# The last network of an FNO kernel with float32r fc1, a ring of seven PSUM banks, and the next image's loads on GpSimd's queue

## What was changed

- fc1 takes float32r operands. Each unit is split into a part rounded to float32r (`high`) and the rest. For one block of pixels a stack holds in each strip 10 rows of the high part, 10 of the rest and 10 of the high part again; VectorE makes it by a shuffle of 32 partitions, SyncE's queue overwrites the middle 10 rows by four transfers, and a copy on VectorE rounds the stack into place. The weights `f1w` hold high, high and low parts, so one matmul gives the sum of three products. There are 32 stacks per image, in 4 slots.
- fc1's tiles (512 per image) go around PSUM banks 0 to 6 in groups of 4 and 3; ScalarE takes one group per instruction. The sums of fc2 of a whole unit stay in bank 7, and VectorE adds once per unit instead of once per batch.
- In the last Fourier layer ScalarE copies all four banks of the first six units and three of the other five; VectorE copied two of each before.
- The 50 loads of the next image are issued by GpSimd's queue, each after a given Silu group, instead of SyncE's.
- The weights of blocks, and their store and reload, are gone; the sums of the first modes move to bank 6 with another order; the places of the next image's statistics among the batches move.

The diff, cut to its core:

```diff
+        s_stack = [sem(f"stack{n}_loaded") for n in range(4)]; s_round = sem("stack_rounded"); s_shuffled = sem("stack_shuffled")
...
-        HEAD_MM2, HEAD_X1, HEAD_OUT, HEAD_FO = 2, 2, 1, 2
...
+        TILES = 4 * FFP
+        GROUPS = [(7 * (q // 2) + 4 * (q % 2), 3 + (q + 1) % 2) for q in range(2 * TILES // 7 + 1)]
+        GROUPS = [(t, min(n, TILES - t)) for t, n in GROUPS if t < TILES]
+        NG = len(GROUPS)
+        STACKS = FFP // G
+        SLOTS = 4
+        LAST_ALONE = 6
+        PACED_FROM = 2
...
-        OPERANDS_AT, CHUNKS_AT, MEAN_AT, CENTRED_AT, VARIANCE_AT = BATCHES - UNITS, 20, 37, 43, 49
+        OPERANDS_AT, CHUNKS_AT, MEAN_AT, CENTRED_AT, VARIANCE_AT = BATCHES - UNITS, 17, 33, 43, 53
...
+        SUM_BANK = 7
+
+
+        def group_with(tile):
+            return 2 * (tile // 7) + (tile % 7 >= 4)
+
+
+        def act_of_group(q):
+            return (acts[:, 0:2048], acts[:, 2048:4096], single[:, :], spare)[q % 4].rearrange("p (s z) -> p s z", s=4)
+
+
+        def act_of_tile(tile):
+            q = group_with(tile)
+            return act_of_group(q)[:, tile - GROUPS[q][0], :]
+
+
+        def unit(u, mem=hmem):
+            return mem[:, 2048 * u:2048 * u + 2048].rearrange("p (s z) -> p s z", s=4)
+
+
+        def high(u):
+            if u >= 3:
+                return unit(u % 2)
+            return xt[:, 2048 * (u % 2):2048 * (u % 2) + 2048].rearrange("p (s z) -> p s z", s=4)
+
+
+        def stack(n, h=hmem, w=work):
+            if n < 12 or n in (14, 15):
+                at = (0, 2048, 6144, 4096)[n % SLOTS]
+                return w[:, at:at + 2048].rearrange("p (s z) -> p s z", s=4)
+            return unit(2 + n % SLOTS, h)
...
                                               ).then_inc(s_out, 16)
 
                 sp_.wait_ge(s_ot, i * 4 + 4)
-                sp_.wait_ge(s_blockst, 16)
-                sp_.dma_start(single[:, 0:NBLK * FCW1], blockw_d[:, :]).then_inc(s_blockw, 16)
                 residual(0)
                 residual(1)
...
+                def lows(n):
+                    u, k = divmod(n, NBLK)
+                    sp_.wait_ge(s_shuffled, i * STACKS + (n + 1))
+                    for c in range(4):
+                        sp_.dma_start(stack(n)[32 * c + WID:32 * c + 2 * WID], unit(u)[32 * c + k:32 * c + 3 * WID:NBLK]
+                                      ).then_inc(s_stack[n % SLOTS], 16)
...
+                        if NBLK * u + k + 3 < STACKS:
+                            lows(NBLK * u + k + 3)
+                        if following < nb and (u, k) in ((5, 2), (7, 1)):
+                            to_memory(u // 7)
+                        if following < nb and (u, k) in ((6, 1), (8, 0)):
+                            to_everyone(u // 8)
...
-                        first = PACE * (u - PACED_FROM)
-                        for n in range(first + 3 * k, first + min(3 * k + 3, PACE)):
-                            if following < nb and 0 <= n < PARTS:
-                                sp_.wait_ge(s_silu, i * (2 * FFP) + (24 * u + 3 * (n - first) + 1))
-                                load(sp_, following, n)
...
-                def fc1(p):
-                    n, g = divmod(p, G)
-                    u, k = divmod(n, NBLK)
-                    for r in range(4):
-                        mm = nc.tensor.matmul(PS[:, fc_bank(p, r), :], block_w[32 * r:32 * r + 32, k, g, :],
-                                              unit(u)[32 * r:32 * r + 32, g, :],
+                def fc1(q):
+                    first, count = GROUPS[q]
+                    for tile in range(first, first + count):
+                        n, g, r = tile // (4 * G), tile // 4 % G, tile % 4
+                        if tile % (4 * G) == 0:
+                            pe.wait_ge(s_round, i * STACKS + (n + 1))
+                        mm = nc.tensor.matmul(PS[:, tile % 7, :], f1w[32 * r:32 * r + 32, g, :],
+                                              stack(n, hmem_r, work_r)[32 * r:32 * r + 32, g, :],
                                               start=True, stop=True, tile_position=(32 * r, 0))
-                        if r in (0, 3):
-                            mm.then_inc(s_fc1, 1)
-
-
-                def fc2(p, bank, first):
+                    mm.then_inc(s_fc1, 1)
+
+
+                def fc2(p):
                     u, kg = divmod(p, BLOCKS)
                     k, g = divmod(kg, G)
+                    if kg == 0:
+                        pe.wait_ge(s_fo, i * PU + (u + HEAD_FO))
                     for c in range(4):
-                        mm = nc.tensor.matmul(PS[32 * c:32 * c + 32, bank, :], f2w[:, k, g, :],
-                                              act(p)[:, c, :],
-                                              start=first, stop=not first, tile_position=(0, 32 * c))
-                    return mm
+                        mm = nc.tensor.matmul(PS[32 * c:32 * c + 32, SUM_BANK, :], f2w[:, k, g, :], act_of_tile(4 * p + c),
+                                              start=kg == 0, stop=kg == BLOCKS - 1 or p == FFP - 1, tile_position=(0, 32 * c),
+                                              skip_group_check=True)
+                    if p % 2:
+                        mm.then_inc(s_fc2, 1)
...
                 pe.wait_ge(s_fcw, 1)
-                pe.wait_ge(s_blockw, (i + 1) * 16)
+                pe.wait_ge(s_fcsplit, 1)
                 pe.wait_ge(s_hrow, (i + 1) * (4 * PU) - 1)
-                pe.wait_ge(s_hlast, (i + 1) * PU - 1)
-                for m in range(BATCHES + 1):
-                    if m < BATCHES:
-                        if m:
-                            pe.wait_ge(s_silu, i * (2 * FFP) + (4 * m - 1))
-                        fc1(2 * m)
-                        if m > 1:
-                            pe.wait_ge(s_fo, i * BATCHES + (m - 1 + HEAD_FO))
-                        if m:
-                            pe.wait_ge(s_silu, i * (2 * FFP) + 4 * m)
-                        else:
-                            pe.wait_ge(s_hrow, (i + 1) * (4 * PU))
-                            pe.wait_ge(s_hlast, (i + 1) * PU)
-                        fc1(2 * m + 1)
-                    if m:
-                        pe.wait_ge(s_silu, i * (2 * FFP) + (4 * m + (m < BATCHES)))
-                        fc2(2 * m - 2, sum_bank(m), True)
-                        fc2(2 * m - 1, sum_bank(m), False).then_inc(s_fc2, 1)
+                pe.wait_ge(s_hlast, (i + 1) * (PU - LAST_ALONE) - 1)
+                fc1(0)
+                pe.wait_ge(s_hrow, (i + 1) * (4 * PU))
+                pe.wait_ge(s_hlast, (i + 1) * (PU - LAST_ALONE))
+                fc1(1)
+                spin(SUM_BANK, 1)
+                for q in range(NG):
+                    pe.wait_ge(s_silu, i * NG + (q + 1))
+                    if q + 2 < NG:
+                        fc1(q + 2)
+                    first, count = GROUPS[q]
+                    for p in range(first // 4, (first + count) // 4):
+                        fc2(p)
...
                         at = pixel_bank(lay, u)
                         if lay < LAYERS - 1:
                             nc.scalar.activation(unit(u), PS[:, at:at + 4, :], ACT.Silu).then_inc(s_hrow, 1)
                         else:
-                            nc.scalar.activation(unit(u)[:, 0:2], PS[:, at:at + 2, :], ACT.Identity).then_inc(s_hrow, 1)
-                for s in range(2 * FFP):
-                    p, rest = divmod(s, 2)
-                    act_.wait_ge(s_fc1, i * (2 * FFP) + (s + 1))
-                    strips, bank = (slice(1, 4), fc_bank(p, 1)) if rest else (slice(0, 1), fc_bank(p, 0))
-                    nc.scalar.activation(act(p)[:, strips, :], PS[:, bank:bank + (3 if rest else 1), :],
+                            banks = 4 if u < LAST_ALONE else 3
+                            nc.scalar.activation(unit(u)[:, 0:banks], PS[:, at:at + banks, :], ACT.Identity).then_inc(s_hrow, 1)
+                for q in range(NG):
+                    act_.wait_ge(s_fc1, i * NG + (q + 1))
+                    first, count = GROUPS[q]
+                    nc.scalar.activation(act_of_group(q)[:, 0:count, :], PS[:, first % 7:first % 7 + count, :],
                                          ACT.Silu).then_inc(s_silu, 1)
...
+            def split(i, u, strips=slice(0, 4)):
+                V.tensor_copy(high(u)[:, strips, :].bitcast(F32R), unit(u)[:, strips, :])
+                V.drain()
+                V.tensor_tensor(unit(u)[:, strips, :], unit(u)[:, strips, :], high(u)[:, strips, :], ALU.subtract)
+                V.drain()
+
+
+            def shuffle(i, n, half=None):
+                u, k = divmod(n, NBLK)
+                for part in (0, 1) if half is None else (half,):
+                    strips = slice(2 * part, 2 * part + 2)
+                    V.stream_shuffle(stack(n)[:, strips, :], high(u)[:, strips, :], [NBLK * (q % WID) + k for q in range(3 * WID)] + [30, 31])
+                if half != 0:
+                    V.drain().then_inc(s_shuffled, 1)
+
+
```

(123 more changed lines are left out.)

84 lines of the change are left out of this document (27 added, 57 removed).

## The program it belongs to

```python
def reference(x, ...):                       # x: 32 x 8 x 256 x 256, float32
    x = x + _L0_conv_ref(_gn(x), ...)        # 3x3 masked convolution, relu, 1x1
    x = x + _L1_conv_ref(_gn(x), ...)
    return x

def _L1_conv_ref(x, ...):                    # G = 4 groups, SC = 2, WID = 10
    h = _gconv1x1(h, fc0_w, fc0_b)           # of x and a grid, to 4 x 10 channels
    for i in range(4):
        h1 = _spectral_conv(h, sp_w1[i], sp_w2[i])
        h2 = _gconv1x1(h, w_w[i], w_b[i])
        h = h1 + h2
        if i < 3:
            h = _gswish(h, betas[i])
    h = _gswish(_gconv1x1(h, fc1_w, fc1_b), betas[3])   # per group 10 -> 128 channels
    return _gconv1x1(h, fc2_w, fc2_b)                   # per group 128 -> 2 channels
```

## The kernel as it stood

| | before |
|---|---|
| time, median of 3 runs | 2076.66 us (2047.38 to 2240.97) |
| the profiled execution: time / span of its slowest core | 2046.05 us / 2044.3 us |
| TensorE matmul busy | 1951.3 us, 95% of the span |
| ScalarE busy | 1341.0 us, 66% |
| VectorE busy | 923.5 us, 45% |
| GpSimd busy | 48.6 us, 2% |
| chain that ended last | PE 90%; DVE 3%; ACT 3%; fc1 (L786) 26%, fc2 (L797) 23% |

### Its profile

One profiled execution on the slowest core, in us unless ns is written; L12 is line 12 of the kernel. 1 busy time (PEld: TensorE's weight loads), 2 busy tenths in 40 slices (PEclk: granted clock), 3 DMA queues, 4 the chain that ended last, 5 costly groups with the idle time before them and its releaser, 6 DMA issues.

```text
span 2044.3 us, 66135 instructions; the slowest of 8 cores (2034.7 to 2044.3 us)
## 1 busy us (share of the span) xinstructions
PE 1951.3 (95%) x30788; PEld 776.5 (38%) x30788; DVE 923.5 (45%) x1269; ACT 1341.0 (66%) x1317; POOL 48.6 (2%) x55
## 2 busy tenths in 40 slices
PE   4799999999989999999999999999998999999998
PEld 1355532222245553222224555222223555522222
DVE  6787731222457772122256775222226677511111
ACT  1144459999724447999954442999993444499997
POOL 6100000000000000000000000000000000000000
PEclk9799999999989999999999999999999999999999
DMA  8211121221141111132032112013104111100000
GB/s 211 76 43 28 27 48 39 58 53 21 27 109 28 27 34 25 44 68 34 18 64 73 28 28 49 19 45 71 26 12 106 31 28 27 49 1 17 10 17 11
DMA packets 64267, 88.42 MB, mean 43 GB/s; under 512 B 10896, under 2 KB 60016, under 8 KB 61808
## 3 DMA queue, kind: packets, MB, share of 16 engines
q1 hardware_dynamic: 59817, 78.20, 16.7%
q10 hardware_dynamic: 4175, 5.98, 1.0%
HBM read 66.51 MB, written 17.63 MB: 41 GB/s over the span
## 4 chain that ended last, share of the span: by engine, by line
PE 90%; DVE 3%; ACT 3%; issue 2%; DVEq 1%; ACTq 0%; POOL 0%
PE PS L786 26%; PE PS L797 23%; PE PS L723 9%; PE PS L731 8%; PE PS L676 7%; PE PS L534 4%; PE PS L608 3%; PE PS L638 3%; PE PS L544 1%; PE PS L694 1%; ACT hmem L870 1%; PE PS L654 1%; PE PS L594 1%; PE PS L659 1%; ACT work L877 1%
## 5 line engine op out<-in xcount | busy, mean ns | idle before, releaser
L877 ACT ACTIVATE work<-PS 128x512 f32<-128x512 f32 x608 | 575.4, 1028 | 43.1 <-PE PS L786 43.1
L786 PE MATMUL PS<-hmem,single 32*128 32x512 f32 x4096 | 567.1, 637 | 6.7 <-ACT work L877 4.4
L786 PEld LDWEIGHTS PS<-hmem,single 32*128 32x128 f32 x4096 | 167.3, 183 | 406.5 <-ACT work L877 114.9
L797 PE MATMUL PS<-work,f2w 128*32 128x512 f32 x2432 | 297.4, 599 | 0.0
L870 ACT ACTIVATE hmem<-PS 128x2048 f32<-128x2048 f32 x132 | 248.0, 1879 | 60.1 <-PE PS L731 43.5
L851 ACT ACTIVATE gst<-PS 128x264 f32<-128x264 f32 x80 | 29.7, 425 | 387.5 <-PE PS L659 196.1
L1248 DVE SCALAR_TENSOR_TENSOR work<-PS,work 128x512 f32<-128x512 f32 x132 | 91.3, 692 | 396.8 <-PE PS L797 396.8
L1161 DVE STREAM_TRANSPOSE work<-hmem 128x2048 f32<-128x2048 f32 x108 | 238.4, 2274 | 46.3 <-ACT hmem L870 46.3
L877 ACT ACTIVATE gst<-PS 128x512 f32<-128x512 f32 (+1 forms) x256 | 249.3, 1037 | 0.0
L731 PE MATMUL PS<-late,gst 24*128 24x256 f32 x2816 | 185.7, 396 | 3.1 <-issue 2.9
L731 PEld LDWEIGHTS PS<-late,gst 24*128 24x128 f32 x2816 | 130.9, 184 | 100.1 <-issue 80.1
(11 more groups left out here) (148 smaller groups left out, 1436.7 us busy)
## 6 DMA issues: line engine op xcount, KB each, us to landing
work<-in_x SPq DMA_DIRECT2D x161, 128.0 KB, 2.5
wspec<-in_spec_w SPq DMA_DIRECT2D x96, 90.0 KB, 2.1
hmem<-x_d SPq DMA_DIRECT2D x16, 528.0 KB
x_d<-work SPq DMA_DIRECT2D x64, 128.0 KB, 3.7
wspec<-in_spec_w SPq DMA_DIRECT2D x96, 60.0 KB, 2.1
single<-blockw_d SPq DMA_DIRECT2D x4, 768.0 KB, 5.1
work<-x_d SPq DMA_DIRECT2D x48, 64.0 KB
wspec<-x_d SPq DMA_DIRECT2D x48, 64.0 KB
```

The lines of the kernel that those rows point to most:

```text
L786: mm = nc.tensor.matmul(PS[:, fc_bank(p, r), :], block_w[32 * r:32 * r + 32, k, g, :], unit(u)[32 * r:32 * r + 32, g, :], start=True, stop ...
L797: mm = nc.tensor.matmul(PS[32 * c:32 * c + 32, bank, :], f2w[:, k, g, :], act(p)[:, c, :], start=first, stop=not first, tile_position=(0, ...
L877: nc.scalar.activation(act(p)[:, strips, :], PS[:, bank:bank + (3 if rest else 1), :], ACT.Silu).then_inc(s_silu, 1)
```

## Expected

TensorE bounds the last network before, ScalarE after: 256 us becomes 240 per image, 16 us saved each, 65 over four, other stages changing little. From 2047 us this gave 1982 us, range 1940 to 2040.

## On the chip

Faster: a run takes 4.1% less time than it did.

The changed kernel takes 1977.85 us, the median of 4 runs (1972.11 to 1982.4). Against the kernel before the ratio is 0.959, with a 95% interval of 0.9466 to 0.9715: it is faster by about 4%. The profiled execution takes 1976.05 us, its slowest core has a span of 1973.9 us, and that core's span before was 2044.3 us: 70.4 us less.

What follows compares the result with a forecast made beforehand.

Steps and rivals of the forecast that it cites:

- 232 us per network: Last network: ScalarE becomes the limit; 512 tiles take 244 us, overlap takes about 0.085 us off each instruction, 147 groups leave 232.
- 16 us saved per network: Last network: 256 us before and 240 after, so 16 us saved per image, 65 over four.
- the lump for hiccups: Last network: "some hiccups" take ScalarE's 232 us to the 240 us expected per image.
- TensorE's need: Last network: with fc1 matmuls at half cost or less, at most some 190 of 252 us, so TensorE leaves the path.
- 235 us per image: VectorE: shuffles and roundings 157 us, plus some 50 for splits and 30 for the next image, just under ScalarE.
- strongest way to the other side: VectorE, in order and awaiting low parts' DMA, starves TensorE: stage near 260 us, time near 2070; no separate chance given.
- 2.4 us for rounding a stack: VectorE: about 2.4 us per rounding, from 1225 ns per 1024 copied, over 32 stacks per image.
- The shuffle: VectorE: about 2.5 us per shuffle of a stack, from 726 ns per 512 shuffled, over 32 stacks per image.

## Review

### Why the prediction was right, and where its terms were off

**The main cause.** The kernel got faster because fc1 as one float32r instruction per tile took TensorE off the path of the last network. With fc1 alone put back to plain float32, everything else of the change kept, the kernel took 2171.06 us instead of 1977.85: 193 us more, and slower than before the change, as the new groups cost plain float32 more than the old ones did (283.6 us per network against 255.6). TensorE then works 282.99 of 283.70 us in a last network, where with float32r it works 200 of 230. What the larger Silu groups add beside float32r was not run: before, ScalarE was 236.84 of 252 us busy, which is 240 us for a whole network, an estimate of what it would need in the old groups; in the new ones an undisturbed network takes 230. So some 10 us per network may be theirs. The changes outside the last network were not run alone either.

**The mechanism as forecast.** The prediction said that TensorE sets the rate before (251 of 252 us busy) and that ScalarE would be next, at 232 us per network when it never waits. It is the limit, a little lower: in an undisturbed stretch Silu groups of seven tiles together start every 3.09 us, 512 tiles come to 226 us, and the last network, without loads, takes 230 us on the mean of the cores. The Trainium skill says in "TensorEngine Tiling (Array Packing)", section "PSUM Bottleneck", that tiling speeds up TensorE but not the evacuation of PSUM, so that the copy out of PSUM may become the bottleneck; here TensorE was relieved by other means, and the trace shows the same, with ScalarE, which empties fc1's banks, 228.31 of 230.10 us busy in that network.

**The total.** 1982 us were forecast, from 16 us saved per network; 1977.85 were measured. On the slowest core the four networks gave 62.7 us of the 70.4 by which its span fell, where 65 had been forecast. That the sum came so near is in part luck: the lump for hiccups, below, had no source.

**TensorE's need was set too low.** The prediction held that at half the cost of fc1 or less it would need at most some 190 us. It works 200 to 208 us, and 198 where nothing disturbs it. Fc1 fell from 567.1 to 312.3 us over the kernel, 55% rather than half: a group of three tiles takes as long as one of four (0.50 us each), there are 147 groups, and in the stops TensorE runs at half its clock. Fc2, which the prediction left as it was, grew: it is busy 138.25 us in the last network, against 121.99 in one network before. Nothing hung on it, since ScalarE stayed above.

**VectorE was sized too high.** The prediction took 235 us per image, just under ScalarE and part of it ahead of the network, and its strongest way to the other side was a VectorE that rounds late and starves TensorE. VectorE works 167 to 169 us in the networks with loads. Per image the shuffles take 86 us, the roundings 39 and the splits 39, where 80, 77 and 50 had been forecast. The term that failed most is the 2.4 us for rounding a stack, taken from a copy of 1024 elements out of PSUM in 1225 ns: a copy or cast of 2048 elements within SBUF takes 1227 ns. The shuffle (2 x 1353 ns for a stack, 2.5 us forecast) was near. The Trainium skill has that split in "VectorE: DVE Perf Modes", sections "The perf-mode tier table (the rule you actually need)" and "Why PSUM operands drop a tier": 1227 ns for a float32 copy of 2048 elements in SBUF, in a double-rate mode that an operand in PSUM rules out for float32. The trace agrees, with 1227 ns for the rounding of 2048 elements and 1225 for half as many out of PSUM.

**The hiccups were taken as a lump.** To the 232 us of a network the prediction added 8 us of hiccups for no stated cause. Undisturbed networks need none beyond 230 us; the first three of the changed kernel take 239.3 us in the mean. That this meets the 240 forecast is luck, for the lump named nothing. Most of the 9 us lies in two stops per network: ScalarE is idle for 10.2 us of a network with loads, 8.4 of them within 45 us after a store of a column of statistics, and for 1.5 us of the last network. In a stop the low rows of a stack, the middle 10 rows that SyncE's queue writes, land 13 to 17 us after issue (core 7, image 0), and the rounding waits. The stops go when the two columns of statistics, 512 bytes each and stored in pieces of 4 bytes during the loads, are left out: the first three networks then take 230.3 us. Stored in the last image, without loads beside them, the columns still make VectorE wait up to 4.1 us for low rows on four cores, but that network takes 229.5 us in the mean, as without them. In the prediction the delay of low rows by DMA stood only in the way to the other side, as a lasting limit; it came as two short stops per network. Whether the DMA engines or DRAM hold the transfers back in such a stretch was not separated.

**The move of the loads to GpSimd's queue, of which no gain was forecast, gave none:** with the 50 loads of an image back on SyncE's queue the kernel took 1976.68 us.

### What to carry to other kernels

When two engines are within a few per cent of each other in a stage, the gain of relieving the first ends at the second: here fc1 shed 45% of its TensorE time and the network shortened by 10% at best, as ScalarE needs 226 to 230 us of the 255.6. Size an operation by a row with the same memories on both sides: a copy from PSUM cost twice a copy within SBUF per element. And keep stores in 4-byte pieces away from loads and urgent transfers: two stores of 512 bytes in such pieces, beside loads, cost some 9 us per network. One piece of 512 bytes from one partition in their place cost nothing that shows; how to bring a column of 128 partitions into one piece was not tried.

### What the runs showed of the hardware that was not expected

A group of three row strips costs TensorE as much as four: 1.13 against 1.14 us in float32, 0.50 against 0.50 in float32r. So banks used in groups of 4 and 3, good for ScalarE's fixed cost, cost TensorE 15% more passes of fc1 (147 against 128), which is most of why the changed kernel with fc1 in plain float32 took 283.6 us per network, 28 us more than the kernel before: 19 more passes of 1.1 us are 21 of them.

A stop brings slow stretches with it. Windows of the kernel after around the first stop of image 0 (columns: window, length; busy time and instructions of TensorE, its weight loads, VectorE, ScalarE and GpSimd; granted clock, DMA share, GB/s):

```profile
428.00:436.00 8.00, 4.52 (x41) 1.09 (x38) 5.08 (x7) 5.53 (x5) 1.04 (x2) 0.99 0.49 30
436.00:446.00 10.00, 7.27 (x34) 1.42 (x34) 3.03 (x2) 6.34 (x4) 1.04 (x2) 0.67 0.45 119
446.00:452.00 6.00, 5.66 (x27) 1.30 (x27) 2.95 (x6) 3.33 (x2) 1.00 (x2) 0.50 0.21 63
452.00:456.00 4.00, 3.76 (x23) 0.91 (x23) 3.88 (x6) 2.60 (x2) 0.04 (x1) 0.50 0.45 78
456.00:466.00 10.00, 9.48 (x77) 2.08 (x69) 7.39 (x15) 10.00 (x8) 2.90 (x4) 0.99 0.33 80
```

The timelines of ScalarE, TensorE and VectorE show what stood still (L890 is the Silu of the last network, L802 fc1, L1229 the rounding; in brackets the idle time before, and what ended it):

```profile
434.44 1.45 ACT L890 ACTIVATE gst<-PS 128x1536 f32<-128x1536 f32 x1 [2.48 <-remote]
435.95 0.80 PE L802 MATMUL PS<-stacks_in_h,f1w 32*128 32x512 f32 x3 [2.42 <-ACT gst L890]
444.96 1.23 DVE L1229 CAST stacks_in_h<-hmem 128x2048 fp32r<-128x2048 f32 x1 [6.97 <-DMA hmem<-hmem]
446.34 0.80 PE L802 MATMUL PS<-stacks_in_h,f1w 32*128 32x512 f32 x4 [3.07 <-DVE stacks_in_h L1229]
```

TensorE was idle twice. The first time it was not the low rows: ScalarE stood still for 2.48 us until 434.44, released by something that the profile does not name, and TensorE waited 2.42 us for its Silu. The next fc1, at 435.95, already takes 0.80 us instead of 0.50: TensorE is granted half of its clock (0.50, the level of 1.2 GHz) until about 442.6. The second time VectorE waited 6.97 us for the low rows, and TensorE 3.07 us for VectorE; from 446 to 456 the clock is at 0.50 again. Eight instructions of fc2 take 1.9 us there and 1.04 at full clock, so the network, limited by ScalarE otherwise, is limited by TensorE for some 10 us after the rows have landed.

ScalarE's records grow while it runs without a pause. The groups of the kernel after with shapes kept apart (columns: busy, mean ns of one, idle before), first the Silu of the last networks, then that of the layers:

```profile
L890 ACT ACTIVATE work<-PS 128x2048 f32<-128x2048 f32 x148 | 310.9, 2101 | 9.2 <-PE PS L802 9.2
...
L883 ACT ACTIVATE hmem<-PS 128x2048 f32<-128x2048 f32 x132 | 248.0, 1878 | 59.1 <-PE PS L743 43.1 <-PE PS L735 16.0
```

The same Silu of 2048 columns is recorded with 2101 ns in the mean where it mostly runs without pauses and with 1878 where it waits each time. With fc1 in plain float32, where ScalarE has to wait, the same L890 has 1875 ns. The starts do not drift, as the last network of the kernel after shows:

```profile
1871.51 3.23 ACT L890 ACTIVATE work<-PS 128x2048 f32<-128x2048 f32 x2
...
1877.69 3.28 ACT L890 ACTIVATE work<-PS 128x2048 f32<-128x2048 f32 x2
...
1883.87 1.98 ACT L890 ACTIVATE work<-PS 128x2048 f32<-128x2048 f32 x1
```

Fourteen tiles take 6.18 us from start to start, 3.09 for seven, though the records grow. The distance between starts is its rate; the sum of durations is not.
